# Three score banks and one output bank in a causal attention pipeline

## The diff under test

Three banks take scores, one takes the output of both query halves in turn. Scores are issued two units ahead, also across the border of two groups. The `NM` unit moves from step 31 to step 33. In each layer the k half of the first stack is read on ScalarE's DMA queue, issued there ahead of the first copy of V.

```diff
+BANKS = 3
-        steps[NST - LEAD + 1].append(("NM", it + 1, 0))
+        steps[NST - LEAD + 3].append(("NM", it + 1, 0))
-        ps_s = [pb(f"ps_s{i}", [P, 512], F32) for i in range(2)]
-        ps_o = [pb(f"ps_o{i}", [P, 512], F32) for i in range(2)]
+        ps_s = [pb(f"ps_s{i}", [P, 512], F32) for i in range(BANKS)]
+        ps_o = pb("ps_o", [P, 512], F32)
...
-                for stack, what, parts in ((qs[it % RING], 0, Q_PARTS), (ks[it % RING], 1, K_PARTS)):
...
+                read_part(sp, it, 0)
+                if it >= 1:
+                    read_part(sp, it, 1)
...
-                if total >= 2:
-                    pe.wait_ge(p_ready, START + total - 1)
-                bank, r = ps_s[total % 2], it % RING
+                if total >= BANKS:
+                    pe.wait_ge(p_ready, START + total - BANKS + 1)
+                bank, r = ps_s[total % BANKS], it % RING
...
-                if kt == 0 and it >= 1:
-                    pe.wait_ge(o_copied, START + 2 * (it - 1) + c + 1)
+                if kt == 0 and (it >= 1 or c == 1):
+                    pe.wait_ge(o_copied, START + 2 * it + c)
...
-            scores(0, 0)
+            for n in range(BANKS - 1):
+                scores(0, n)
             for it in range(NGRP):
                 for n in range(NST):
-                    if n + 1 < NST:
-                        scores(it, n + 1)
+                    if NST * it + n + BANKS - 1 < NST * NGRP:
+                        scores(*divmod(NST * it + n + BANKS - 1, NST))
                     for u in steps_of[it][n]:
                         unit(u)
...
-                if it + 1 < NGRP:
-                    scores(it + 1, 0)
...
             for u in first:
+                if u == ("V", 0, 0):
+
+                    for i in range(2):
+                        act.wait_ge(cq_out[i], START + 32)
+                    read_part(nc.scalar, 0, 1)
                 read(u)
```

More of the change, by code:

```diff
@@ L270, in wait_stack_in, with read_part @@
             engine.wait_ge(stack_in[it % RING], START + 192 * (it // RING + 1))
+        def read_part(queue, it, what):
+            b, g = divmod(it, NG)
+            stack, parts = ((qs, Q_PARTS), (ks, K_PARTS))[what]
+            for s, part in enumerate(parts):
+                of = stack_dram[b % 2, what, part, HG * DH * g:HG * DH * (g + 1), :].rearrange("(h d) t -> d h t", d=DH)
+                queue.dma_start(stack[it % RING][DH * s:DH * s + DH, :, :], of).then_inc(stack_in[it % RING], 16)
         @block.sync
@@ L290, in read_stack @@
                     sp.wait_ge(s_psum, START + NST * (it - RING + 1))
-                for stack, what, parts in ((qs[it % RING], 0, Q_PARTS), (ks[it % RING], 1, K_PARTS)):
-                    for s, part in enumerate(parts):
-                        of = stack_dram[b % 2, what, part, HG * DH * g:HG * DH * (g + 1), :].rearrange("(h d) t -> d h t", d=DH)
-                        sp.dma_start(stack[DH * s:DH * s + DH, :, :], of).then_inc(stack_in[it % RING], 16)
+                read_part(sp, it, 0)
+                if it >= 1:
+                    read_part(sp, it, 1)
             def place_max(it):
@@ L421, in products @@
                     v0 = VW * (HG * (it % NG) + h)
-                    mm = nc.tensor.matmul(ps_o[c][32 * h:32 * h + 32, off:512], v_aug[:, it // NG % 2, kt, v0:v0 + 32], probs[:, at, h, off:512],
+                    mm = nc.tensor.matmul(ps_o[32 * h:32 * h + 32, off:512], v_aug[:, it // NG % 2, kt, v0:v0 + 32], probs[:, at, h, off:512],
                                           start=(kt == 0), stop=(kt == 4 * c + 3))
@@ L512, in take_products @@
                     wait_read(act, [("O", it - 1, c)])
-                nc.scalar.copy(oT[:, c, :], ps_o[c][:]).then_inc(o_copied, 1)
+                nc.scalar.copy(oT[:, c, :], ps_o[:]).then_inc(o_copied, 1)
             def read(u):
@@ L548, in _ @@
                     off = q0 - 512 * c
-                    to, of = probs[:, q % PROBS, heads[0]:heads[-1] + 1, off:512], ps_s[(NST * it + n) % 2][:, 0:len(heads) * w]
+                    to, of = probs[:, q % PROBS, heads[0]:heads[-1] + 1, off:512], ps_s[(NST * it + n) % BANKS][:, 0:len(heads) * w]
                     of = of.rearrange("p (h n) -> p h n", h=len(heads))
```

## The computation

```python
q, k, v = heads(x @ Wq), heads(x @ Wk), heads(x @ Wv)
att = einsum('bhid,bhjd->bhij', q, k) / 16 ** 0.5
att = where(causal, att, -inf)
out = einsum('bhij,bhjd->bhid', softmax(att), v) @ Wout
x = x + out
```

## Where the time went without the edit

| | |
|---|---|
| median of 3 runs | 4450.33 us (4447.86 to 4460.27) |
| profiled execution | 4454.18 us, its span 4452.5 us |
| busy over the span | PE 3362.7 us (76%), DVE 2433.4 us (55%), ACT 1646.7 us (37%), POOL 1171.0 us (26%) |
| 1200 to 1600 us (second attention layer) | PE 353.41, DVE 289.72, ACT 213.82 us busy of 400 |
| copies of the maxima into the q stack | 144 in all, median 1.8 us from issue to landing; two successive groups' issues at 1328.68 and 1369.92 us |
| first stack of the first layer | q half issued at 64.24 us (2.67 us), k half at 66.95 us (2.78 us), TensorE's first use of it at 77.66 us |

### One profiled run, no edit

How to read it: one execution, slowest core, us unless ns; L and a number is a source line. 1 busy time by engine, 2 the same in 40 slices (tenths; PEclk the granted TensorE clock), 3 DMA queues, 4 the chain that set the end, 5 groups by cost and what they waited for, 6 DMA issues and landing times. The chain is left out here.

```text
span 4452.5 us, 60226 instructions
## 1 busy us (share of the span) xinstructions
PE 3362.7 (76%) x19964; PEld 2068.6 (46%) x19964; DVE 2433.4 (55%) x5376; ACT 1646.7 (37%) x3220; POOL 1171.0 (26%) x1367
## 2 busy tenths in 40 slices
PE   6899999699889999989889899952551787762352
PEld 3343443488634444368734444431451555542352
DVE  3666665222387766532277767738324666668421
ACT  0454556133245555633235555620111322220110
POOL 5324231122311111132311111100673111210474
PEclk8999999799989999989979999965675698985676
DMA  5323231100143323100042323230674000021477
GB/s 127 55 41 72 37 65 16 42 0 0 47 69 52 73 44 58 16 1 0 10 85 59 65 43 66 30 113 24 153 162 119 0 1 0 0 90 47 114 159 180
DMA packets 224217, 260.03 MB, mean 58 GB/s; under 512 B 28144, under 2 KB 180848, under 8 KB 223344
## 3 DMA queue, kind: packets, MB, share of 16 engines
q1 hardware_dynamic: 199408, 219.32, 21.9%
q0 software_dynamic: 24576, 37.77, 4.8%
HBM read 168.98 MB, written 86.84 MB: 57 GB/s over the span
## 5 line engine op out<-in xcount | busy, mean ns | idle before, releaser
L617 DVE TENSOR_REDUCE attn_m<-attn_ps_a 128x1 f32<-128x512 f32 (+3 forms) x1920 | 1113.5, 628 | 337.0 <-PE attn_ps_a L470 172.7
L551 ACT ACTIVATE attn_probs<-attn_ps_s 128x512 f32<-128x512 f32 (+2 forms) x1920 | 991.2, 556 | 604.5 <-PE attn_ps_s L404 591.6
L404 PE MATMUL attn_ps_s<-attn_qs,attn_ks 99*128 99x512 bf16 (+3 forms) x2304 | 694.4, 333 | 132.0 <-ACT attn_probs L551 121.0
L467 PE MATMUL attn_ps_a<-attn_ks,attn_qs 96*128 96x512 bf16 (+3 forms) x2304 | 737.3, 342 | 51.1 <-DMA attn_ks<-stacks 23.7
L365 POOL TENSOR_SCALAR_AFFINE_SELECT attn_probs<-attn_probs 128x512 f32<-128x512 f32 x384 | 248.6, 650 | 1459.7 <-ACT attn_probs L551 1451.5
L404 PEld LDWEIGHTS attn_ps_s<-attn_qs,attn_ks 99*128 99x128 bf16 x2304 | 198.1, 97 | 596.4 <-ACT attn_probs L551 442.2
L422 PE MATMUL attn_ps_o<-attn_probs,attn_v_aug 128*32 128x512 f32 (+3 forms) x4608 | 453.7, 513 | 13.3 <-POOL attn_probs L365 13.3
L467 PEld LDWEIGHTS attn_ps_a<-attn_ks,attn_qs 96*128 96x128 bf16 x2304 | 229.6, 100 | 198.7 <-DVE attn_m L617 81.5
L470 PE MATMUL attn_ps_a<-causal_q,ident_b 128*128 128x128 bf16 x1536 | 320.3, 227 | 0.0
L819 POOL TENSOR_TENSOR mlp_mid_lo<-mlp_whole,mlp_mid_hi 128x512 fp32r<-128x512 f32 x128 | 164.3, 1289 | 394.0 <-ACT mlp_mid_hi L836 394.0
L422 PEld LDWEIGHTS attn_ps_o<-attn_probs,attn_v_aug 128*32 128x32 f32 x4608 | 123.1, 112 | 245.6 <-issue 171.7
(11 more groups left out here) (276 smaller groups left out, 6323.3 us busy)
## 6 DMA issues: line engine op xcount, KB each, us to landing
stacks<-attn_cq SPq DMA_DIRECT2D x96, 384.0 KB, 2.4
attn_qs<-stacks SPq DMA_DIRECT2D x288, 128.0 KB, 4.2
attn_ks<-stacks SPq DMA_DIRECT2D x288, 128.0 KB, 6.7
moe1e_w_gu<-in_gate_up SPq DMA_DIRECT2D x64, 192.0 KB, 3.1
moe2e_w_gu<-in_gate_up SPq DMA_DIRECT2D x64, 192.0 KB, 3.2
moe_rows<-moe_rows SPq DMA_DIRECT2D x16, 640.0 KB, 3.9
moe_sums<-moe_zeros SPq DMA_DIRECT2D x2, 4224.0 KB, 16.0
moe_sums<-x_res SPq DMA_DIRECT2D x2, 4096.0 KB, 16.0
```

The source lines that it names most:

```text
L404: mm = nc.tensor.matmul(bank[:, w * i:w * i + w], ks[r][0:KALL, h, 128 * kt:128 * kt + 128], qs[r][0:KALL, h, q0:q0 + w], start=True, stop ...
L467: mm = nc.tensor.matmul(bank[:, w * i:w * i + w], qs[r][0:KSUM, h, 128 * qt:128 * qt + 128], ks[r][0:KSUM, h, k0:k0 + w], start=True, stop ...
L551: nc.scalar.activation(to, of, ACT.Exp, scale=DH ** -0.5).then_inc(p_ready, 1)
L617: nc.vector.tensor_reduce(to, of, AX.X, ALU.max, negate=False).then_inc(mine(u), 1)
```

## Timing with the edit

Run time went up by 1.7%.

The changed kernel is slower: 4526.07 us (median of 4 runs, 4519.62 to 4533.37) against 4449.09 us of the kernel before (4 runs), a ratio of 1.0169, with a 95% interval of 1.0145 to 1.0194. The profiled execution spans 4526.8 us.

What follows compares the result with a forecast made beforehand. TensorE was taken to set the pace in the attention layers, in lumps. A net 1.3 us per group, 0.9 counted over 45 boundaries, gave 40 us saved, layer starts zero: 4410 us, range 4345 to 4468 us.

Steps and rivals of the forecast that it cites:

- The wait itself: At each group border, TensorE's next-group scores would wait about 2.3 us for the copied row maxima, transposed two steps later.
- 2.8 + 0.8 - 2.3 = 1.3 us per group: Per attention group: third-bank gain plus removed transpose wait minus new maxima wait; 0.9 us counted over 45 boundaries, 40 us.
- The gain: In attention, two stored score tiles would remove some 60% of about 4.6 us lost per group between TensorE and ScalarE: 2.8 us.
- the 0.8 us saved at the transpose: At the group border, the transpose's 0.79 us wait for VectorE would go once it is issued two steps later.
- The one output bank: In attention, the single output bank should cost nothing: copy after step 17, next use step 21; likewise 4 and 10.
- The start of a layer: Stack read on ScalarE's queue saves about 2.7 us issue per layer, but delays value copies; put at zero, within 3 us.
- The named way to a slower time: VectorE's reduces replace most removed ScalarE waits: 1 us gained per group, 2.3 us wait stays, 4475 us; slower by over 0.3%: 0.23.

## Looking back

### Why the prediction was wrong

The prediction was 4410 us (4345 to 4468 us), faster by 40 us; the time is 4526.07 us, slower by 77.

**The main cause of the measured outcome.** Attention is worked through in groups, and the first scores of a group need that group's row maxima, which are transposed and then copied by DMA into its q stack. The change asks for them earlier (the first scores now stand ahead of the products at the end of the group before) and supplies them two steps later (the transpose moves from step 31 to step 33). At 45 group borders TensorE waits for the copies, 118.4 us in all where it waited 0.4 us before. At 39 of the 45 its granted clock then falls to half and stays there for some microseconds of full work. With the first scores put back behind the products and all else of the change kept, the kernel took 4382.56 us, 143.5 us less than with the full change and 69 us less than before. With the transposes alone put back to step 31 it took 4419.49 us.

**The wait itself was foreseen.** The prediction worked out 2.3 us per border from the transpose's time, the issue and the landing of the copies; the trace shows 118.4 / 45 = 2.6 us. This step held as a mean, and in part by luck: from the transpose to the scores it assumed 4.5 us, with 1.55 us of them up to the first copy's issue; at one border of the second layer they were 5.57 and 2.50 us and the wait was 3.15 us. Over the 45 borders the waits run from 1.2 to 4.0 us.

**The step that failed: "2.8 + 0.8 - 2.3 = 1.3 us per group".** This sum adds a gain of 2.8 us from the third score bank and a wait of 0.8 us that goes at the transpose, and takes off the new wait of 2.3 us; 0.9 of the 1.3 us was counted. Two things were wrong in it; by the estimates below the first is the larger.

- A wait of TensorE was priced as its length only. It has a second price, which is missing from the sum: at one border the granted clock fell during 3.1 us without work, and the next 4.2 us of full work ran at 0.50, so they did what 2.1 us do at full clock. Over the layers' group intervals the clock was 0.95, where it had been 0.99. With 12 matmuls without purpose put into each wait, so that the engine hardly idled, the kernel took 4476.46 us, 49.6 us less than the full change, although the borders then took 144.5 us in place of 118.4. So the clock's share is about 75 us, 1.7 us per border; the 153 us that TensorE spent at half clock behind the waits give the same. The Trainium skill, in "TensorE: Matmul & The Clock Gate", section "HAM oscillation — how this bites in real kernels", describes a kernel that waits for DMA in every tile and begins each next tile at half clock. The trace agrees, at 39 borders of 45: at one of them 0.40 us from start to start of 512-column matmuls behind the wait, 0.22 us once the clock is back.
- The gain was too large. The third bank was to remove some 60% of an estimated 4.6 us per group; the visible waits of TensorE for ScalarE fell from 121.0 to 72.4 us, 40%. And the 0.8 us saved at the transpose was read off one border; over all borders those waits were 15.4 us before and 6.0 us after, 0.2 us per border.

Put together as estimates over 45 borders: 118 us of waits, about 75 us of clock and about 10 us at the layers' starts are some 203 us; the kernel is 77 us slower, so all the rest of the change gained about 126 us, 2.8 us per border where 3.6 (2.8 + 0.8) were expected. This 2.8 is a remainder, and no run measured it by itself. The same working gives some 113 us for the kernel with the transposes at step 31, and some 98 us for the one with the scores behind the products, which stores no tiles ahead across the border.

**The one output bank costs nothing visible.** The prediction said so, since its copy comes four or more steps ahead of its next use. No wait of TensorE for that copy appears, and the version with the single bank and late border scores is the fastest of all. ScalarE's new waits for value products, 271.7 us, looked like a limit of the four `probs` buffers; with the scores late at the border they fell to 59.1 us without a buffer more. With the transposes at step 31, which only shortens the border wait, they were 180.9 us. So they belong to the order at the border, in which the products stand behind the early scores; how much of them is that order and how much the wait, no run separates.

**The start of a layer** was put at zero, within 3 us. The k half on ScalarE's queue lands earlier, and TensorE no longer waits for it (9.1 us in the first layer before). But ScalarE issues it ahead of its copies of V, and TensorE now waits for their banks instead (10.0 us in the first layer), ahead of the second half of the projections; the first copy of maxima came 7.5 us later there. With that half back on SyncE's queue the kernel took 4515.66 us. Mis-sized, but by some 10 us only, and the spread of the run times is as large.

**The named way to a slower time**, a gain of 1 us per group with the wait staying, had the right wait and the right sign, and gave 4475 us (its 45 x 0.5 us is 22.5 and not 25). It too left out the clock. Its reason did not come about: TensorE's waits for banks that VectorE's reduces hold hardly rose, from 21.0 to 22.3 us.

What stays open: why the third bank takes only 40% of the waits for ScalarE. No run changed the number of banks alone.

### What to carry to other kernels

Issuing work further ahead moves the moment at which each of its inputs is needed, and not only the one the buffer was meant for; follow every wait of the moved instruction, and if a producer is moved at the same time, see that both do not eat the same slack. Price an idle stretch of TensorE from two sides, its length and the clock behind it: here 118 us of waits cost about 75 us more through half-speed work, and shortening them from 2.6 us to some 1.2 us gave 107 us back, 64 of them waits. Matmuls without purpose, put into a suspected wait, tell the two prices apart. When an engine seems newly held by buffers, look whether the instruction that frees them stands, in another engine's order, behind the wait you already know.

### What the runs showed of the hardware that was not expected

At one border TensorE did nothing for 3.1 us between stretches of full work; the granted clock was 1.00 before, fell in that gap, and was 0.50 (1.2 GHz in place of 2.4) for the next 4.2 us of uninterrupted matmuls. Much shorter waits did the same, but not each time: of the nine waits of about 1.25 us at the borders of the changed kernel, three were followed by half clock and six were not. With the transposes at step 31, at one border a wait of 1.33 us left the clock at 1.00; over all, it fell behind 9 of 36 waits, shorter ones than 2.25 us among them, while one of 2.25 us left it up. Matmuls whose result is overwritten kept the clock up as well as useful ones: 0.99 with 12 of them in each wait, against 0.95 without.
